# Four graph layers on one core: scatters that land row by row, pieces of a zero fill, and gathers of unused tiles

### What does this kernel compute?

```python
# before each block: h = max(layernorm(x), 0)
# L0: aggr = segment_sum(h[src] + edge_attr_96, dst);      x += (1 + eps) * h + mlp(aggr)
# L1: aggr = segment_sum(relu(h[src] + edge_attr_32 @ We + be), dst);  x += batchnorm_mlp(h + aggr)
# L2: three graph convolutions, out = segment_sum(norm * hw[row], col), each with a residual
# L3: three attention layers with 4 heads:
e = leaky_relu(alpha_s[src] + alpha_d[dst], 0.2)
ex = exp(e - segment_max(e, dst)[dst])
out = segment_sum(h[src] * ex / (segment_sum(ex, dst)[dst] + 1e-16), dst)
```

### Which lines change?

Four things. A landing is one row (125 landings), and `due` counts rows. The zero fill has a semaphore for each piece; ScalarE issues the small last piece first and, after its issues, counts the pieces that have ended, in that order. Each of the first 12 rows of scatters waits only for as many pieces as its last destination needs; VectorE works that number out, and SyncE waits for it and passes it on. The last batch of each attention layer leaves out the gathers of the four unused tiles. The loads of windows stay behind the tenth row.

```diff
+    UNUSED = TILES - (-(-E // P) + NB - 1)
...
-    ROWS_TOGETHER = 5
-    LANDINGS = EP // ROWS_TOGETHER
-    EARLY = 2
+    LANDINGS = EP
+    EARLY = 10
+    FILLING = 12
...
# SyncE, in chase_strips
-                sp.wait_ge(due_ready, 1)
+                sp.wait_ge(due_ready, 2)
...
# SyncE, before rel_rows is stored
+            sp.wait_ge(due_ready, 1)
+            for n in range(FILLING):
+                sp.wait_ge(filled, nc.sync.value_load(fill_due[0:1, n:n + 1], min_val=1, max_val=NG))
+                sp.sem_inc(row_filled, 1)
...
# GpSimd, attention_rows
-                            for n in range(U):
+                            for n in range(min(U, TILES - UNUSED - U * (8 * it + BG * half + q))):
...
# GpSimd, the scatters
-            pool.wait_ge(zeroed, 16 * NG)
             pool.wait_ge(slots_ready, 1)
...
-                pool.wait_ge(scattered[n % 2], 16 * ROWS_TOGETHER * CHUNKS * (n // 2 + 1))
+                pool.wait_ge(scattered[n % 2], 16 * CHUNKS * (n // 2 + 1))
                 pool.sem_inc(landed, 1)
             for n in range(LANDINGS):
                 if n == EARLY:
                     load_windows()
-                for p in range(ROWS_TOGETHER * n, ROWS_TOGETHER * (n + 1)):
-                    for f in range(p, SORTED, P):
-                        pool.indirect_dma_start(every_count, bass.IndirectOffsetOnAxis(ap=slot_of[:, f:f + 1], axis=0),
-                                                tally[:, f:f + 1], None).then_inc(scattered[n % 2], 16)
+                if n < FILLING:
+                    pool.wait_ge(row_filled, n + 1)
+                elif n == FILLING:
+                    pool.wait_ge(filled, NG)
+                for f in range(n, SORTED, P):
+                    pool.indirect_dma_start(every_count, bass.IndirectOffsetOnAxis(ap=slot_of[:, f:f + 1], axis=0),
+                                            tally[:, f:f + 1], None).then_inc(scattered[n % 2], 16)
                 if n:
                     landing(n - 1)
             landing(LANDINGS - 1)
...
# ScalarE
-            for g in range(NG):
+            for g in [NG - 1, *range(NG - 1)]:
                 width = WIDE if g < NG - 1 else 2 * P
                 act.dma_start(counts[g, :, 0:NB, 0:width],
-                              zeros[:, 0:width].unsqueeze(1).broadcast_to([P, NB, width])).then_inc(zeroed, 16)
+                              zeros[:, 0:width].unsqueeze(1).broadcast_to([P, NB, width])).then_inc(zeroed[g], 16)
+            for g in [NG - 1, *range(NG - 1)]:
+                act.wait_ge(zeroed[g], 16)
+                act.sem_inc(filled, 1)
...
# VectorE: pieces that a row needs; rows that a group needs, now without the division by five
+            link(v.tensor_scalar(last_group, dst_i[:, EF - 1:EF], wide_bits, None, right))
+            link(v.tensor_copy(stat[0:EP, 1, NG:NG + 1], last_group))
+            link(v.tensor_scalar(stat[0:EP, 1, NG:NG + 1], stat[0:EP, 1, NG:NG + 1], 2.0, float(NG), ALU.add, ALU.min))
...
+            v.tensor_copy(fill_due[:, :], psD[0:1, 3 * P:3 * P + FILLING]).then_inc(due_ready, 1)
...
# VectorE, the attention batch
-                    dve.wait_ge(t.gathered[half], 16 * BT * it + 16 * BT)
+                    rows_of = BT - (UNUSED if batch_no == BATCHES - 1 else 0)
+                    dve.wait_ge(t.gathered[half], 16 * BT * it + 16 * rows_of)
```

More of the change, by code:

```diff
@@ L79, in gnn_kernel @@
     assert NG % 2 == 1 and NBP - NB == Q - 1 and PAIR_STEPS % RING == 0 and NB < SRCS - SORTED // WIDE and NB * P + EP <= NG * WIDE
-    assert STRIPS % CHASE_RING == 0 and EP % ROWS_TOGETHER == 0 and 26 - LO_BITS + TALLY_BITS <= 24 and EF < 1 << TALLY_BITS
+    assert STRIPS % CHASE_RING == 0 and 26 - LO_BITS + TALLY_BITS <= 24 and EF < 1 << TALLY_BITS
     assert LOADS % 2 == 0 and LOADS <= GROUPS and 1 < LAST_LOAD < U and LAG + 2 <= RING0 and RING1 - LAG <= SIX and SIXES <= 2 * ROUNDS1 + 2
@@ L148, in gnn_kernel @@
         due = sb("due", [1, NG - 1], i32)
+        fill_due = sb("fill_due", [1, FILLING], i32)
         H_flat = H[:, :, :].rearrange("p b d -> p (b d)")
@@ L239, in gnn_kernel @@
         x_in, dst_in, const_in, weights_in = sem("x_in"), sem("dst_in"), sem("const_in"), sem("weights_in")
-        src_in, places_in, zeros_ready, zeroed = sem("src_in"), sem("places_in"), sem("zeros_ready"), sem("zeroed")
+        src_in, places_in, zeros_ready = sem("src_in"), sem("places_in"), sem("zeros_ready")
+        filled, row_filled = sem("filled"), sem("row_filled")
+        zeroed = [sem(f"zeroed{g}") for g in range(NG)]
         slots_ready, scattered, landed = sem("slots_ready"), [sem(f"scattered{n}") for n in range(2)], sem("landed")
@@ L785, in _ @@
             nc.tensor.matmul(psD[0:1, 2 * P:2 * P + NG - 1], ones[0:EP, 0:1], stat[0:EP, 1, 0:NG - 1],
+                             start=True, stop=True)
+            nc.tensor.matmul(psD[0:1, 3 * P:3 * P + FILLING], stat[0:EP, 1, NG:NG + 1], ident[0:EP, 0:FILLING],
                              start=True, stop=True).then_inc(keys_turned, 1)
@@ L1254, in _ @@
             link(v.scalar_tensor_tensor(low, mark, float(1 << TALLY_BITS), low, ALU.mult, ALU.add))
+            last_group = tiles_i[0:EP, 2:3]
+            link(v.tensor_scalar(last_group, dst_i[:, EF - 1:EF], wide_bits, None, right))
+            link(v.tensor_copy(stat[0:EP, 1, NG:NG + 1], last_group))
+            link(v.tensor_scalar(stat[0:EP, 1, NG:NG + 1], stat[0:EP, 1, NG:NG + 1], 2.0, float(NG), ALU.add, ALU.min))
             v.tensor_scalar(stat[0:EP, 1, 0:NG - 1], block_starts[0:EP, Q:Q * NG:Q], first_dst, None, ALU.is_gt)\
@@ L1268, in _ @@
             dve.wait_ge(slots_ready, 1)
+            v.tensor_copy(fill_due[:, :], psD[0:1, 3 * P:3 * P + FILLING]).then_inc(due_ready, 1)
+            dve.wait_ge(due_ready, 1)
             rows_due = stat[0:1, 1, 0:NG - 1]
-            link(v.tensor_scalar(rows_due, psD[0:1, 2 * P:2 * P + NG - 1], 205.0, 205.0 * (ROWS_TOGETHER - 1), ALU.mult, ALU.add))
+            link(v.tensor_copy(rows_due, psD[0:1, 2 * P:2 * P + NG - 1]))
             link(v.tensor_copy(due[:, :], rows_due))
-            link(v.tensor_scalar(due[:, :], due[:, :], 10, None, right))
             v.tensor_scalar(due[:, :], due[:, :], 1, None, ALU.max).then_inc(due_ready, 1)
-            dve.wait_ge(due_ready, 1)
+            dve.wait_ge(due_ready, 2)
             link(v.tensor_scalar(dst_i, dst_i, P.bit_length() - 1, None, ALU.logical_shift_right))
@@ L1607, in _ @@
             last.then_inc(cols_made, 1)
-            dve.wait_ge(zeroed, 16 * NG)
+            dve.wait_ge(filled, NG)
             chase_sums(Stage("L0sum"))
```

### What did one profiled run look like?

One profiled execution on the slowest core, in us unless ns is written; L12 is line 12 of the kernel. 1 busy time (PEld: TensorE's weight loads), 2 busy tenths in 40 slices (PEclk: granted clock), 3 DMA queues, 4 the chain that ended last, 5 costly groups with the idle time before them and its releaser, 6 DMA issues.

```text
span 12528.7 us, 138143 instructions
## 1 busy us (share of the span) xinstructions
PE 6112.6 (49%) x36085; PEld 5325.8 (43%) x36085; DVE 5102.4 (41%) x15838; ACT 4054.6 (32%) x10426; POOL 7913.5 (63%) x8266
## 2 busy tenths in 40 slices
PE   0198731255555567998344343334434443434443
PEld 0188621234444445777343343333333433433333
DVE  8455400033223224222444444544444444444445
ACT  0199400034444440000333333233333323333332
POOL 1877777557777750000677777667777766777775
PEclk8555765676666667999555555555555555555555
DMA  8044431222222214666222222222222222222222
GB/s 279 18 102 103 126 85 37 59 45 53 53 53 53 53 39 135 215 215 207 67 68 67 68 68 67 54 67 69 68 67 68 68 52 70 67 68 68 67 68 59
DMA packets 1053028, 1038.95 MB, mean 83 GB/s; under 512 B 641834, under 2 KB 758358, under 8 KB 1052336
## 3 DMA queue, kind: packets, MB, share of 16 engines
q1 hardware_dynamic: 704544, 611.05, 16.7%
q0 software_dynamic: 264160, 337.47, 12.3%
q10 hardware_dynamic: 83664, 82.78, 2.0%
HBM read 935.74 MB, written 96.55 MB: 82 GB/s over the span
## 4 chain that ended last, share of the span: by engine, by line
POOL 60%; issue 21%; PE 11%; DVE 5%; ACTq 2%; DMA 1%; ACT 1%; DVEq 0%; POOLq 0%; SPq 0%; PEldq 0%
POOL sb_HG L562 47%; POOL edge_counts L613 13%; PE sums L952 3%; ACTq L631 2%; PE sums L889 1%; PE psA L952 1%; PE psB L952 1%; PE psD L952 1%; PE psC L952 1%; DVE sb_ACC L1917 1%; PE psD L873 0%; DMA sb_HG<-attention_table,sb_NOW 0%; DMA edge_counts<-sb_LW 0%; PE psA L840 0%; ACT sb_H L671 0%
## 5 line engine op out<-in xcount | busy, mean ns | idle before, releaser
L562 POOL DMA_INDIRECT sb_HG<-attention_table,sb_NOW x4992 | 4733.3, 948 | 3103.8 <-DVE sb_NOW L1747 1583.1
L889 PE MATMUL sums<-sb_HG 128*128 128x100 f32 x9984 | 2068.9, 399 | 443.6 <-ACT sb_HG L675 427.9
L889 PEld LDWEIGHTS sums<-sb_HG 128*128 128x128 f32 x9984 | 2035.3, 313 | 453.6 <-ACT sb_HG L675 436.9
L613 POOL DMA_INDIRECT edge_counts<-sb_HG x1625 | 1630.6, 1003 | 764.6 <-issue 495.2
L671 ACT ACTIVATE sb_H<-sb_iota_row,sb_H 128x128 f32<-128x128 f32 x6656 | 2028.9, 387 | 142.6 <-PE sums L889 68.6
L562 POOL DMA_INDIRECT sb_HG<-feature_table,sb_NOW x1612 | 1521.0, 944 | 667.8 <-issue 491.0
L1917 DVE TENSOR_TENSOR sb_ACC<-sb_ACC,sums 128x100 f32 x4992 | 1275.1, 255 | 1154.6 <-PE sums L889 620.8
L899 PEld LDWEIGHTS sums<-sb_HG 128*128 128x128 f32 x6656 | 1297.2, 294 | 341.6 <-issue 341.4
L899 PE MATMUL sums<-sb_HG 128*128 x6656 | 1311.7, 378 | 171.7 <-DVE sb_ACC L1464 75.5
L740 ACT ACTIVATE psC<-sb_SB 128x128 f32<-128x128 f32 x156 | 43.8, 281 | 3933.0 <-DVE sb_SB L1870 3933.0
L1464 DVE TENSOR_TENSOR sb_ACC<-sb_ACC,sums 128x97 f32 (+1 forms) x3328 | 848.8, 255 | 606.3 <-PE sums L899 124.7
(11 more groups left out here) (442 smaller groups left out, 8902.8 us busy)
## 6 DMA issues: line engine op xcount, KB each, us to landing
sb_HG<-edge_counts SPq DMA_DIRECT2D x1152, 256.0 KB, 3.3
sb_H<-rel_rows SPq DMA_DIRECT2D x312, 512.0 KB, 3.9
sb_HG<-attention_table,sb_NOW POOLq DMA_INDIRECT x4992
sb_HG<-in_edge_attr_dram SPq DMA_DIRECT2D x201, 384.0 KB, 3.6
edge_counts<-sb_LW ACTq DMA_DIRECT2D x12, 6272.0 KB, 42.5
edge_counts<-sb_HG POOLq DMA_INDIRECT x1625
sb_HG<-feature_table,sb_NOW POOLq DMA_INDIRECT x1612, 2.4
sb_EA<-in_edge_attr_dram SPq DMA_DIRECT2D x201, 128.0 KB
```

Source lines behind the costliest of these rows:

```text
L562: pool.indirect_dma_start(to, None, rows, bass.IndirectOffsetOnAxis(ap=index, axis=0)).then_inc(landed, 16)
L613: pool.indirect_dma_start(every_count, bass.IndirectOffsetOnAxis(ap=slot_of[:, f:f + 1], axis=0), tally[:, f:f + 1], None).then_inc(scatte ...
L889: last = nc.tensor.matmul(bank[:, k // 4, k % 4 * width:(k % 4 + 1) * width], HOT[:, hot, k, :], G[:, slot, k, 0:width], start=True, stop= ...
```

### How fast was the old version?

| | |
|---|---|
| Time, median of 3 runs | 12538.65 us (12530.42 to 12541.1) |
| Profiled execution, its own time | 12530.91 us |
| Its span in the trace | 12528.7 us |
| Busy, share of the span | POOL 63%, PE 49%, PEld 43%, DVE 41%, ACT 32% |
| Chain that ended last, by engine | POOL 60%, issue 21%, PE 11%, DVE 5% |

### Did it help?

New time over old: 0.9947, so faster.

The changed kernel takes 12,472.65 us (median of 5 runs, 12,461.23 to 12,476.7) against 12,538.65 us before. The ratio is 0.9947, with a 95% interval of 0.9934 to 0.996: 66 us faster, between 50 and 83 us. Forecast were 12,486 us, 53 us faster, in a range that holds the measured time; 13 us more were gained than forecast.

The account below looks back on a forecast made before the run. GpSimd was taken to bound the kernel, by scatters until about 2431 us and by gathers in the attention layers. 23 + 18 + 15 - 3 = 53 us gained gave 12,486 us, range 12,464 to 12,512 us.

Parts of the forecast that it names:

- The start: First scatter, held until the whole zero fill ends, starts once ScalarE has issued all pieces: 23 us gained, passed on in full.
- The relay by SyncE: Before the first scatter, SyncE passing on the wait for the fill's pieces costs some 3 us.
- the issue: In ScalarE's zero fill, the last big piece leaves its queue earlier, perhaps at 248 us.
- The end of L0: Last whole strip group, due at 123 of 125 landings, starts one row plus the last landing earlier: 18 us gained.
- The gathers: In each of three attention layers, four of 1,664 gathers fall away at the last batch's end: 15 us gained.
- The cost of the waits: On GpSimd, 100 extra landings each cost a met wait and an increment: 3 us taken off the gain.
- The rival that was named: Scatters sharing DMA engines and short-lead waits stall GpSimd 0.7 us a row, 87 us: 12,573 us; slower by over 0.2%: 0.03.

### Why was the prediction right, and where it was too low?

**The main cause.** GpSimd issues the scatters and later the attention gathers one after the other, and it is on the path in both stages. The kernel became 66 us faster because this chain of GpSimd's starts earlier, because less work is left behind its end in L0, and because it has 12 gathers fewer in L3. In the two profiles the first scatter starts at 252.8 us and no longer at 273.9, the time from the last scatter to the first gather of L1 falls from 177.8 to 152.0 us, and the gathers of L3 take 6443.4 us where they took 6455.2. Taken alone, the fill in pieces brought 20 us (12 to 35), landings by rows 25 us (15 to 38) and the left-out gathers 17 us (4 to 26) on one chip. That is 62 us together, inside the 50 to 83 us measured for the whole change, so the parts add up within these intervals.

**The start was right.** The forecast said that the slots (the places in the count matrix that the scatters write to) are ready at 207 us, but that the first scatter can only start when ScalarE, held in its issues of the zero fill, begins to report the pieces: 23 us gained. ScalarE's last issue ended at 251.7 us and the first scatter started at 252.8 us, 21.1 us earlier than before. The relay by SyncE cost 1.1 us, not the 3 us that were guessed, and the issue ended 4 us later than guessed.

**The end of L0 was mis-sized: 18 us forecast, 25 us found.** The step that failed is the release of the last whole group of strips (the parts of the count matrix that SyncE loads for the matmuls of L0). There are twelve whole groups and a small last one, and the twelfth needs 123 of the 125 rows of scatters. The forecast counted a landing as reported when all 13 scatters of the next row had started, which left one row and the last landing as head start. The traces show the report much earlier. In the changed kernel SyncE loads the group's first strip at 2381.12 us, between the first and the second scatter of the next row:

```profile
2379.87 0.96 POOL L624 DMA_INDIRECT edge_counts<-sb_HG  x1 [0.30 <-issue]
2381.12 2.09 SPq L475 DMA_DIRECT2D sb_HG<-edge_counts  x4
2381.14 0.96 POOL L624 DMA_INDIRECT edge_counts<-sb_HG  x1 [0.30 <-issue]
```

The report stands in the program behind that row, so 12 of its scatters, 15 us of work, had not started when it took effect. The profile of the kernel before has the same distance, and could have been read for it:

```profile
2333.74 0.96 POOL L613 DMA_INDIRECT edge_counts<-sb_HG  x1 [0.30 <-issue]
2334.99 2.08 SPq L471 DMA_DIRECT2D sb_HG<-edge_counts  x4
2335.01 0.96 POOL L613 DMA_INDIRECT edge_counts<-sb_HG  x1 [0.30 <-issue]
```

There the last but two of the groups, due at 23 landings, is released while 12 scatters of the 24th landing are still to start (77 follow at 2335.01 us and later, 65 of them the last landing). The kernel before with landings by rows alone shows it a third time: its group is released at 2401.64 us, between the first two scatters of the row. So the head start was 32 us, from 2381.1 to the last landing at 2413.6 us, longer than the group's 25.6 us of loads. All of them fitted in, so the gain is about the length of these loads and not the head start. With that one group held until all 125 landings the time from the last scatter to the first gather of L1 became 27.3 us longer again, which shows that the gain of landings by rows comes from this group and not from the other eleven.

**The gathers were right.** Forecast were 15 us for 12 gathers of 0.95 us and 0.30 us of issue time each. Left out alone they made the gathers of L3 14.5 to 15.9 us shorter than in two kernels with all of them on the same chip. Together with the rest of the change less shows: 11.8 us in the changed kernel's profile (6443.4 us against 6455.2), and 6444.0 us with the last whole group held. In both, one gather takes 949 ns in the mean where it was 948; over 4,980 gathers one ns is 5 us, which is enough for the difference. What makes the gathers longer there is not shown.

**The cost of the waits was less than allowed.** The forecast took off 3 us for 100 more landings. The scatters' stretch grew by 1.2 us with the whole change and by nothing with landings by rows alone. The rival that was named, stalls of 0.7 us a row from the shared DMA engines and the short lead, does not happen: the first scatters run at 1.26 us while the fill ends, and the 19 times that a scatter waited for an earlier one's landing it waited 5.8 us in all, 0.3 us each, no longer than behind any other scatter.

**12.7 us of the profiled difference are not the change's.** Between the last gather of L1 and the first of L3 the changed kernel's profile is 12.7 us shorter than that of before, with the same matmuls. The chain of waits shows where (start, length, what). The kernel before, in a loop of L1 whose product is at line 873:

```profile
4700.84 1.94 PE psD L873 x8
...
4705.34 1.94 PE psD L873 x8
...
4709.82 1.07 PE psD L873 x8
...
4712.52 1.13 PE psD L873 x8
...
4715.29 1.15 PE psD L873 x8
```

The changed kernel, where the same product is at line 889:

```profile
4628.80 1.94 PE psD L889 x8
...
4633.30 1.06 PE psD L889 x8
...
4636.00 1.13 PE psD L889 x8
...
4658.13 1.15 PE psD L889 x8
```

In both, the eight matmuls fall from 1.94 to about 1.1 us, and a turn of the loop from 4.50 to 2.77 us. Of its 13 turns only the last three are short before, and the last ten in the changed kernel; seven more at 1.73 us each are 12.1 us. From the last gather of L1 to the end of this loop 96.3 us pass before (4620.1 to 4716.4) and 84.0 us with the change (4575.3 to 4659.3), so 12.4 of the 12.7 us lie here. The granted TensorE clock stands behind the counts of the five engines in these windows, first of the kernel before:

```profile
4660.00:4705.00 45.00, 44.16 (x136) 28.06 (x136) 5.08 (x10) 12.56 (x20) 0.00 (x0) 0.50 0.00 1
4712.00:4717.00 5.00, 3.31 (x20) 2.10 (x18) 1.10 (x2) 1.64 (x3) 0.00 (x0) 1.00 0.01 3
```

Then of the changed kernel:

```profile
4616.00:4633.00 17.00, 16.32 (x50) 9.95 (x48) 1.67 (x3) 4.94 (x8) 0.00 (x0) 0.50 0.00 0
4636.00:4660.00 24.00, 20.14 (x116) 13.37 (x116) 5.13 (x10) 9.29 (x16) 0.00 (x0) 1.00 0.00 1
```

It is 0.50 before the step and 1.00 behind it, the levels of 1.2 and 2.4 GHz; TensorE was busy for 44 of 45 us and 16 of 17 us ahead of it. The Trainium skill, in "TensorE: Matmul & The Clock Gate", section "What's actually happening", says that the granted ratio is one of two values only, half or full; the two levels in these rows agree.

The length of that stretch does not follow the change; it follows the number of short turns. It was 1382.0 us before, 1369.3 with the whole change, 1389.5 with the pieces alone, 1375.8 with landings by rows alone, 1369.1 with the left-out gathers alone and 1386.0 for the changed kernel with the last group held. In the same order 3, 10, 0, 6, 10 and 0 of the 13 turns are short. Two of these, the whole change and the kernel with the last group held, contain both the pieces and the left-out gathers and lie 17 us apart. So the step of the clock is taken as a spread between executions, one that a single profile can hand to either kernel; what sets its moment was not tried. The kernel before's own 28 runs lie 27 us apart (12,530.77 to 12,557.31 us), so a spread of this size has room in them; that it is the same spread is not shown. Without this stretch the two profiles differ by 56.7 us, close to the 53 us that were forecast; how much of the 66 us between the medians is luck of this kind is not shown either.

### What carries over to other kernels?

Where one queue of small DMAs sets the time, as here, three places are worth a look, and each can be read from the profile beforehand: what the first waits for, how much of the consumers' work is left behind the last, and how many are issued for nothing. Finer completion reports paid here only for the last of the groups that can start before the final landing; the eleven whole groups ahead of it gained nothing by an earlier start. And a difference of two single profiles is to be split by stage before it is put down to a change: here 12.7 of 69.4 us lay where the change does nothing.

### What did the runs show of the hardware?

An increment that GpSimd makes behind a row of indirect DMAs takes effect while 12 of them have not started, in three kernels alike (2334.99, 2381.12 and 2401.64 us, each between two scatters 1.27 us apart). The landing of the awaited DMAs does not set this moment in the kernel before: there a landing is 65 scatters, and 53 more had started behind the awaited ones at 2334.99 us. The same lead of 12 stands there at four earlier releases (1678.31, 1842.43, 2006.52 and 2170.83 us). That the waiting and the counting run ahead of the scatters by a fixed number of instructions is inferred from these times; it also fits that 100 more waits cost nothing. One earlier release of the changed kernel, at 1710.75 us, came with only nine scatters of the row not started, three later than this lead gives; why stays open. The Trainium skill gives, in "Advanced Engine Details and Errata", section "Engine Queue Depths", a queue depth of 8 for GPSIMD on this chip. The lead that was measured for these DMAs is 12, so that depth alone does not give it; what holds the other four, no run here shows.
